# One long scatter in place of 65 fills of empty slots, placed ahead of the last group, and fewer constant matmuls ahead of both expert phases

### What is the reference?

```python
h = tok(x)                       # batch norm, 3x3 depthwise conv, 64x64 linear
h = concat([cls_tok, h], axis=1)
h = h + attn(layernorm(h))       # causal, scores times 0.99**(i - j), no softmax
xf = layernorm(h)                # T rows
logits = xf @ Wr + br            # 64 experts
topk_logits, topk_idx = top_k(logits, 2)
gates = softmax(topk_logits, axis=1)
out = 0
for e in range(64):
    y = relu(xf @ W1[e] + b1[e]) @ W2[e] + b2[e]
    out = out + combine[:, e:e + 1] * y      # combine holds the two gates of a row
h = h + out
```

### What was edited?

All 65 fills become one indirect DMA on GpSimd: partition e holds 64 empty rows in a row (64 x 71 floats), and its target is the slot where list e ends. The block of empty rows is written by GpSimd in the image buffer, free from group 8 on, ahead of group 10's scatters. The targets, one on each partition, are picked from the row of counts by a product with the identity and a sum along the row, two VectorE instructions more than before. The scatter is issued ahead of the last group's eight. TensorE's constant matmuls between the phases fall from 18, 6 and 8 to 14 and 2 ahead of the first expert phase, and the last batch ahead of the second falls from 4 to 1.

```diff
--- before.py
+++ after.py
@@ -97,7 +97,8 @@
 K_BASE = K_BLK + TK
 K_PRIOR = K_BASE + EXT
 K_EPS = K_PRIOR + TILES * TILES
-K_COLS = K_EPS + 1
+K_PBASE = K_EPS + 1
+K_COLS = K_PBASE + 1
 assert K_COLS >= W
 
 
@@ -123,6 +124,7 @@
     tile = np.arange(TILES)
     k[:, K_PRIOR:K_PRIOR + TILES * TILES] = (tile[None, :] < tile[:, None]).reshape(1, -1)
     k[:, K_EPS] = EPS
+    k[:EXT, K_PBASE] = k[0, K_BASE:K_BASE + EXT]
     return k.astype(np.float32)
 
 
@@ -226,7 +228,8 @@
         tbl_f = sb("tbl_f", [P, 3, TK])
         tbl_i = sb("tbl_i", [P, 5, TK], I32)
         tbl_row = sb("tbl_row", [1, 5, P * TK], I32)
-        pad_row = sb("pad_row", [1, EXT], I32)
+        pad_f = sb("pad_f", [P, 1])
+        pad_at = sb("pad_at", [P, 1], U32)
         ext = sb("ext", [P, 3, EXT])
         half_at = sb("half_at", [P, 5, TK, EXT2])
         parts = sb("parts", [P, 8, EXT2])
@@ -237,6 +240,7 @@
         spare_at = sb("spare_at", [P, 3, SPARES, E])
 
         spare = img[:, :, :, :].rearrange("p a b c -> p (a b c)")
+        pad_rows = spare[0:EXT, 0:HALF * ROW0].rearrange("p (n c) -> p n c", c=ROW0)
         at = [0]
 
         def reuse(n):
@@ -275,7 +279,8 @@
         bias_ok = sem("bias_ok")
         img_ok = sem("img_ok")
         filled = sem("filled")
-        filled_pool = sem("filled_pool")
+        pads_set = sem("pads_set")
+        padded = sem("padded")
         filled1 = sem("filled1")
         weights_in = sem("weights_in")
         cls_step = sem("cls_step")
@@ -354,7 +359,7 @@
         b_sent = [sem(f"b_sent{r}") for r in range(RING)]
 
         POS, LN, SQ, TAIL, ROWS = 5, 4, TILES + 1, 2, 3
-        PADS = 10 + SPARES
+        PADS = 12 + SPARES
         TBL = PADS + 25
         SETUP_V = 5 + PASSES
 
@@ -440,24 +445,6 @@
             eng.wait_ge(cls_step, max(CLS.index(n) for n in names) + 1)
 
 
-        PADS_SP, PADS_ACT = 28, 56
-
-        def pad_extents(eng, lo, hi, done):
-
-            at_once = 8
-            regs = [eng.alloc_register(f"pad{lo}_{k}") for k in range(at_once)]
-
-            def pad(at, n):
-                eng.load(regs[0:n], pad_row[0:1, bass.ds(at, n)])
-                for k in range(n):
-                    first = eng.snap(regs[k], min_val=0, max_val=SLOTS - HALF)
-                    eng.dma_start(slots[bass.ds(first, HALF)], empty[0:HALF, 0:ROW0]).then_inc(done, 16)
-            if hi - lo >= at_once:
-                with eng.Fori(0, (hi - lo) // at_once) as n:
-                    pad(n * at_once + lo, at_once)
-            if (hi - lo) % at_once:
-                pad(hi - (hi - lo) % at_once, (hi - lo) % at_once)
-
         block = ctx.enter_context(nc.Block())
 
 
@@ -491,11 +478,8 @@
             sp.wait_ge(s_conv, 2 * GROUPS)
             sp.dma_start(wall[:], experts).then_inc(weights_in, 16)
 
-            sp.wait_ge(s_tbl, PADS)
-            pad_extents(sp, 0, PADS_SP, filled)
-
-            sp.wait_ge(filled, 16 * (PADS_ACT + 1))
-            sp.wait_ge(filled_pool, 16 * (EXT - PADS_ACT))
+            sp.wait_ge(filled, 16)
+            sp.wait_ge(padded, 16)
             sp.wait_ge(filled1, 16)
             sp.wait_ge(cls_sent, 16)
             for p in range(HOMES):
@@ -561,16 +545,30 @@
             nc.gpsimd.indirect_dma_start(slots, bass.IndirectOffsetOnAxis(cposi[0:B, 0:1], 0),
                                          crow[0:B, :], None).then_inc(cls_sent, 16)
 
+            def pad_ends():
+
+                pool.wait_ge(s_tbl, PADS)
+                pool.wait_ge(pads_set, 3)
+
+                nc.gpsimd.indirect_dma_start(
+                    slots, bass.IndirectOffsetOnAxis(pad_at[0:EXT, 0:1], 0),
+                    pad_rows.rearrange("p n c -> p (n c)"), None).then_inc(padded, 16)
+
             for g in range(GROUPS):
+                if g == GPP + 2:
+                    pool.wait_ge(s_conv, 2 * GPP)
+                    pool.memset(pad_rows, 0.0).then_inc(pads_set, 1)
+                    pool.wait_ge(pads_set, 1)
+                    pool.memset(pad_rows[:, :, DEST:DEST + 1], FAR).then_inc(pads_set, 1)
+                    pool.memset(pad_rows[:, :, RANK1:RANK1 + 1], FAR).then_inc(pads_set, 1)
+                if g == GROUPS - 1:
+                    pad_ends()
                 pool.wait_ge(s_rows, ROWS * (g + 1))
                 pool.wait_ge(s_pos, POS * (g + 1))
                 for t in range(TILES):
                     nc.gpsimd.indirect_dma_start(
                         slots, bass.IndirectOffsetOnAxis(posi[home(g)][:, t:t + 1], 0),
                         rows[home(g)][:, t, :], None).then_inc(s_sent[home(g)], 16)
-            pool.wait_ge(s_tbl, PADS)
-            pad_extents(pool, PADS_ACT, EXT, filled_pool)
-
             last_slot = pool.alloc_register("last_slot")
             pool.reg_mov(last_slot, SLOTS1 - 1)
             last_out = pool.alloc_register("last_out")
@@ -778,14 +776,12 @@
                     pe.matmul(ps_turn[:, :], ident, kc[:, 0:W], start=True, stop=True)
             pe.wait_ge(s_hn2T, GROUPS)
             pe.wait_ge(s_pos, POS * GROUPS)
-            keep_busy(18)
+            keep_busy(14)
             pe.wait_ge(tbl_in_row, 16)
             for p in range(HOMES):
                 pe.wait_ge(s_sent[p], GROUPS // HOMES * TILES * 16)
-            keep_busy(6)
-            pe.wait_ge(filled, 16 * (PADS_ACT + 1))
-            pe.wait_ge(filled_pool, 16 * (EXT - PADS_ACT))
-            keep_busy(8)
+            pe.wait_ge(padded, 16)
+            keep_busy(2)
 
             def turn_unit(arrived, count_of, turned, copied):
                 def turn(n, r):
@@ -840,7 +836,7 @@
             keep_busy(4)
             for r in range(RING):
                 pe.wait_ge(a_sent[r], LAPS * UB * 16)
-            keep_busy(4)
+            keep_busy(1)
             units(pe, (0, turn_unit(b_in, arrived_b, b_turn, b_xT)), (1, hidden_b), (2, outs_b))
 
 
@@ -999,6 +995,7 @@
                 v.wait_ge(s_tbl, n)
             count, rounded, halves = (ext[:, k, :] for k in range(3))
             size, ends, starts, shift, owner, first = (parts[:, k, :] for k in range(6))
+            pad_own = parts[:, 6, 0:EXT]
             mine_of, used_of, owner_of = (spare_at[:, k] for k in range(3))
             ext_base = kc[:, K_BASE:K_BASE + EXT]
             cnt0, cnt1 = cnt[:, 0:E], cnt[:, E:K2 * E]
@@ -1028,7 +1025,11 @@
                 b(6 + SPARES)
                 v.tensor_reduce(owner[:, E:EXT], owner_of, AX.X, ALU.add).then_inc(s_tbl, 1)
                 b(8 + SPARES)
-                v.tensor_tensor(pad_row[:], count[0:1, :], ext_base[0:1, :], ALU.add).then_inc(s_tbl, 1)
+                v.tensor_tensor(pad_own, count, kc[:, K_ID:K_ID + EXT], ALU.mult).then_inc(s_tbl, 1)
+                b(10 + SPARES)
+                v.tensor_reduce(pad_f[:], pad_own, AX.X, ALU.add).then_inc(s_tbl, 1)
+                b(11 + SPARES)
+                v.tensor_scalar(pad_at[:], pad_f[:], kc[:, K_PBASE:K_PBASE + 1], None, ALU.add).then_inc(s_tbl, 1)
 
             def picked(g):
                 v.wait_ge(s_pos, POS * g + 1)
@@ -1507,16 +1508,11 @@
             pipeline((2, square2), (0, h_bias), (1, v_tokens), (0, h_back), (1, q_back), 
                      (2, hn2_back), (0, square1), (2, hn2_keep), (0, keys), (0, hn_back), (0, rest_of_images))
 
-            act.wait_ge(s_tbl, PADS)
-            pad_extents(act, PADS_SP, PADS_SP + 8, filled)
-
             act.wait_ge(s_tbl, TBL)
             act.dma_start(tbl_dram[0:3].rearrange("a p k -> p a k"), tbl_i[:, 0:3, :]).then_inc(tbl_out, 16)
-            pad_extents(act, PADS_SP + 8, PADS_SP + 12, filled)
             act.wait_ge(tbl_out, 16)
             act.dma_start(tbl_row[:, 0:3], tbl_dram[0:3].rearrange("a p k -> a (p k)").unsqueeze(0)
                           ).then_inc(tbl_in_row, 16)
-            pad_extents(act, PADS_SP + 12, PADS_ACT, filled)
 
             def residual_unit(n, r):
                 act.wait_ge(a_in[r], arrived_a(n))
```

### What does the profiler show before the change?

The page is one execution under the profiler, slowest core; times in us unless marked ns, Lnnn a source line. Parts: engine busy times, 40 slices in busy tenths (PEclk is TensorE's granted clock), DMA queues, the critical chain, the costliest instruction groups (busy, mean ns, idle before and its releaser), DMA issues.

```text
span 830.9 us, 18587 instructions
## 1 busy us (share of the span) xinstructions
PE 686.2 (83%) x5072; PEld 460.0 (55%) x5072; DVE 593.4 (71%) x2296; ACT 435.5 (52%) x1518; POOL 464.1 (56%) x462
## 2 busy tenths in 40 slices
PE   2499999999999962879988777988799999999930
PEld 1245665566556652337756555755367777777620
DVE  5236899998999987616777778888357877778720
ACT  4357655656565621029867766674145555555500
POOL 0000445555455445804777777666717777777775
PEclk9889999999999985899999999899899999999975
DMA  8312499960000530222333333221042222222200
GB/s 261 91 27 53 129 186 174 162 100 20 16 20 19 201 139 16 58 47 65 88 80 80 77 71 77 70 63 29 2 112 78 77 80 75 74 75 75 77 20 0
DMA packets 90016, 65.68 MB, mean 79 GB/s; under 512 B 39481, under 2 KB 81380, under 8 KB 89684
## 3 DMA queue, kind: packets, MB, share of 16 engines
q1 hardware_dynamic: 72642, 46.35, 26.6%
q0 software_dynamic: 14656, 17.92, 7.5%
q10 hardware_dynamic: 2642, 0.52, 0.3%
HBM read 30.33 MB, written 33.24 MB: 77 GB/s over the span
## 4 chain that ended last, share of the span: by engine, by line
PE 36%; DVE 24%; ACT 12%; issue 10%; POOL 10%; DVEq 3%; ACTq 2%; DMA 1%; SPq 1%; POOLq 0%
PE ps_turn L778 10%; ACT norms L1456 6%; POOL second_rows L584 6%; POOL out L593 4%; PE ps_k L815 4%; PE ps_q L815 4%; DVE img L1363 3%; PE ps_conv L640 3%; DVE posf L1040 2%; PE ps_q L694 2%; DVE pick L1035 2%; PE ps_conv L798 1%; DVE img L1370 1%; PE ps_q L686 1%; PE ps_v L829 1%
## 5 line engine op out<-in xcount | busy, mean ns | idle before, releaser
L568 POOL DMA_INDIRECT slot_rows<-rows,posi x128 | 142.6, 1114 | 177.3 <-DVE rows L1048 141.3
L778 PE MATMUL ps_turn<-kc 128*128 128x512 f32 x416 | 219.4, 628 | 13.2 <-DMA slot_rows<-empty 5.2
L584 POOL DMA_INDIRECT second_rows<-img,ydst x160 | 159.1, 994 | 88.0 <-issue 45.7
L593 POOL DMA_INDIRECT out<-img,ydst x160 | 156.5, 978 | 66.5 <-issue 45.7
L1363 DVE SCALAR_TENSOR_TENSOR img<-b2s,img 64x64 f32<-64x64 f32 (+1 forms) x544 | 148.3, 283 | 61.0 <-issue 32.0
L1563 ACT COPY work<-wall 128x192 f32 x216 | 58.8, 349 | 76.6 <-issue 57.3
L778 PEld LDWEIGHTS ps_turn<-kc 128*128 128x128 f32 x416 | 69.9, 200 | 39.5 <-issue 33.3
L1456 ACT ACTIVATE norms<-norms 128x64 f32<-128x64 f32 x256 | 61.6, 243 | 45.4 <-DVE norms L1083 45.4
L1525 ACT ACTIVATE img<-img 128x64 f32<-128x64 f32 x160 | 56.8, 427 | 0.0
L1456 ACT ACTIVATION_READ_ACCUMULATOR norms<-norms 128x1 f32 x256 | 48.2, 188 | 0.0
L640 PE MATMUL ps_conv<-img,wtap 128*64 128x512 f32 x192 | 47.1, 643 | 0.4 <-issue 0.4
(11 more groups left out here) (249 smaller groups left out, 1396.0 us busy)
## 6 DMA issues: line engine op xcount, KB each, us to landing
second_rows<-empty SPq DMA_DIRECT2D x1, 10800.0 KB, 84.8
img<-second_rows SPq DMA_DIRECT2D x40, 270.0 KB, 2.9
wall<-experts SPq DMA_DIRECT2D x1, 6144.0 KB, 19.4
img<-slot_rows SPq DMA_DIRECT2D x96, 35.5 KB
second_rows<-img,ydst POOLq DMA_INDIRECT x160, 2.4
out<-img,ydst POOLq DMA_INDIRECT x160
img<-slot_rows SPq DMA_DIRECT2D x128, 17.8 KB
work<-x SPq DMA_DIRECT2D x4, 512.0 KB, 5.8
```

Of the source, the lines that this page charges most:

```text
L568: nc.gpsimd.indirect_dma_start(slots, bass.IndirectOffsetOnAxis(posi[home(g)][:, t:t + 1], 0), rows[home(g)][:, t, :], None).then_inc(s_se ...
L584: nc.gpsimd.indirect_dma_start(slots1, bass.IndirectOffsetOnAxis(ydst[r][:, k:k + 1], 0), xin[r][:, k, :], None, bounds_check=last_slot, o ...
L593: nc.gpsimd.indirect_dma_start(out_rows, bass.IndirectOffsetOnAxis(ydst[r][:, k:k + 1], 0), xin[r][:, k, ACC:ROW1], None, bounds_check=las ...
L778: pe.matmul(ps_turn[:, :], ident, kc[:, 0:W], start=True, stop=True)
```

### How fast was the old version?

| | |
|---|---|
| time, median of 3 runs | 833.18 us (833.02 to 833.5) |
| the profiled execution's own time | 832.6 us |
| its span | 830.9 us |
| busy share of the span: PE, DVE, ACT, POOL | 83%, 71%, 52%, 56% |
| granted TensorE clock, mean | 0.937 |
| granted clock in 330 to 340, 340 to 360, 360 to 400 us | 0.51, 1.00, 0.96 |
| fills (slot_rows<-empty) queued by SyncE, ScalarE, GpSimd | 28, 28, 9 |
| loads of the second expert phase, issue to landing | 2.9 us |

### Did it help?

Faster: a run takes 1.6% less time than it did.

The changed kernel takes 819.42 us (median of 4 runs, 818.33 to 822.61) against 833.34 us before (833.02 to 833.77). The ratio, taken between the means of the runs, is 0.9839, 95% interval 0.981 to 0.9868, or about 13.4 us less (the medians differ by 13.9). The profiled execution took 820.28 us, its span is 818.3 us, against 832.6 and 830.9 before.

A forecast was written before the change was run, and what follows sets the result against it. Between the token phase and the first expert phase a chain of fills, not an engine, was taken as the bound. Gains of 13.5 and 0.7 us less 1.0 us sum to 13.2 us, forecasting 820.0 us, between 816.5 and 826.5.

The forecast's parts named there:

- The last rows: End of the token phase: the last scatter begins at about 350.3 us and its rows land near 353.5.
- The distance from release to the first data: Ahead of the first expert phase: kept at 4.5 us, which gives first data at 358.0 us.
- The loss of ScalarE's lead: Start of the first expert phase: ScalarE, no longer ahead, holds the first copies by about 1 us.
- 13.5 us earlier in effect: First expert phase: effective gain at the first unit's start, with ScalarE holding the first copies by about 1 us.
- about 5 us from issue to landing: Scatter of 65 rows ahead of the last group: about 5 us, from near 341, done before 353.5 even at half rate.
- Fewer constants ahead of the second expert phase: Between the expert phases: a quarter of the constant matmuls leaves the load to decide, near 606.7 us, for 1.3 us.
- a lower clock: Ahead of the second expert phase: may take half of the 1.3 us gained there; 0.7 us enters the sum.
- The zeroing on GpSimd and the two VectorE steps: Token phase: this added work costs perhaps 1 us.
- the sum: Whole kernel: 13.5 + 0.7 - 1.0 = 13.2 us less, for a time of 820.0 us.

### Why was the prediction right?

The kernel was forecast at 820.0 us and took 819.42. The main cause is as forecast. Before, the first loads of the first expert phase waited for 65 separate fills of empty slots. SyncE and ScalarE issued 28 of them each, one after another, and GpSimd 9. The last ones came from ScalarE's queue, which issued them until 362.9 us. From the timeline of the kernel before:

```profile
338.91 22.37 SPq L454 DMA_DIRECT2D slot_rows<-empty  x28
...
351.08 11.85 ACTq L454 DMA_DIRECT2D slot_rows<-empty  x16
```

The share of the DMA engines' time in use was only 0.20 to 0.35 meanwhile: the issuing queues, at 0.7 to 0.8 us for a fill, were the limit, not the bytes. With one scatter of 65 long rows on GpSimd the release (the end of the last wait ahead of the first loads) came at 352.53 us instead of 364.24, and the first unit's transposes on TensorE at 357.20 instead of 372.65. Both parts ahead of the first phase are needed: with the long scatter but the old 32 constant matmuls (filler work for TensorE whose results nobody reads) the kernel took 0.9932 of the time before (TensorE was busy with them until 367.9 us), with the few constants but the 65 fills 0.9964, with both 0.9839.

Point by point:

- The last rows were forecast to land near 353.5 us. They released the loads at 352.53. Their scatter began at 350.07 as reckoned (350.3), but it landed in 2.2 us, where the forecast had allowed 3.2 without giving a source: 1 us too much.
- The distance from release to the first data was carried over from before as 4.5 us; it was 4.65.
- Before, the data of the first two units lay ready while TensorE was still busy with constants, and ScalarE and VectorE were ahead of it. The loss of ScalarE's lead was put at about 1 us. From the first transposes to the first scatter of results it took 12.61 us instead of 11.08, so 1.5 us. The three other kernels in which TensorE waits for the first data show the same, 12.4 to 12.6 us, and the one with the long run of constants has 11.05. But ScalarE is only a part of it: its first copy of the transposes began 1.42 us behind them instead of 0.64, 0.8 us more. The forecast left out that the next units' loads now decide too: the second unit's transposes waited for their data and came 3.0 us behind the first unit's instead of 1.3, the third unit's 6.7 us instead of 4.35. In the trace the chain of what ended last runs over SyncE's loads of the second unit and VectorE's work on it, not over ScalarE's copy.
- The first unit was to start 13.5 us earlier in effect, and with 1 us lost in the token phase the first scatter of results 12.5 us earlier. It began 13.92 us earlier (383.73 to 369.81).
- The long scatter was put at about 5 us from issue to landing. This term was mis-sized: it landed after 10.0 us, and after 8.6 us with nothing behind it. The forecast could bear about 12 us there, so the size cost nothing where it stands. What it did, and what the forecast did not see, is slow another transfer down: the table of blocks took 5.1 us instead of 2.8 on its way out to DRAM, so it now arrives back together with the last rows. With the long scatter behind the last group's rows instead, the table was left alone (3.1 us) but the release came only at 358.45 us; that kernel took 0.9906 of the time before, so the place ahead of the group is worth about 5.6 us.
- The Trainium skill, DMA: Bandwidth & Descriptors, section Anatomy of one DMA, fits a DMA issued from GpSimd as 2.0 us plus its bytes over 436e3 per us, an estimate of 4.7 us for these 1.18 MB. The measurement decides, and it is 8.6 us even with nothing issued behind it: the DMA share fell from 0.98 to 0.75 and 0.44 over the 6 us of the transfer, so the 16 engines were not full to its end. The same page of the Trainium skill, section Queues, rings and completion order, says that each DMA engine takes packets in turn from the queues that have work. The traces show the small transfer lengthened beside the long rows, which agrees; they don't show the order of the packets.
- Fewer constants ahead of the second expert phase were to bring 0.7 us. In the trace they did not: the stretch from the last scatter of the first phase to the first of the second took 19.5 us instead of 19.0. The transposes began 2.2 us sooner after the release, but TensorE ran at half clock for 8.2 us from the release on instead of 3.1. The forecast had let a lower clock take half of the gain; it took more than all of it. With four constants put back the stretch took 20.5 us in one trace, at 6.1 us of half clock, and the kernel 0.9828 of the time before against 0.9839. These times are uncertain by 2.4 us each, so a gain or a loss of 0.7 us can't be seen in them.
- The zeroing on GpSimd and the two VectorE steps were put at 1 us. They cost nothing that shows: the 3.90 us of zeroing fall into a wait of about 5.5 us between two groups, and the long scatter was issued at 339.30, sooner than the last group's first scatter before (339.79).

That the sum was right within 1 us is partly luck, since small terms missed in opposite directions. Too pessimistic were 1 us for the token phase and 1 us for the landing of the last rows; too optimistic were 0.5 us for the start of the first phase and 1.2 us ahead of the second, where 0.7 were to be won and 0.5 were lost. In the first phase the trace has 0.84 us more from its first to its last scatter. The other kernels have 216.6 to 218.6 us for the same stretch, so that is within its spread.

### What carries over to other kernels?

Many small transfers that wait for one number cost an issue each. Made into one indirect transfer with long rows, they cost one issue, if their contents are alike and a table of targets can be had on the partitions. Put such a long transfer ahead of work that has to be issued anyway, so that its landing is hidden, and look which small transfer on the same engines it slows down. When a wait gets shorter, shorten in the same step the filler work that was queued for the longer wait: here neither of the two alone brought half of what both brought. Ahead of the second phase it paid nothing that could be measured: with fewer constants TensorE stayed longer at half clock in the traces, so look at the granted clock before filler work is taken out.

### What was unexpected of the hardware?

GpSimd took 0.94 us to issue 65 rows of 18 KB, as long as for 128 rows of 284 bytes (0.96 us): the length of the rows does not show in its time. From issue to landing the same scatter took 10.0, 10.9 and 11.0 us with eight others behind it, and 8.6 us with none. A table of 4.5 KB took 5.1, 6.1 and 6.0 us beside it, and 2.8 and 3.1 us without it. After a wait of 2.9 to 5.4 us for the last scatters of the first phase, TensorE came back at half clock in five of six traces and at full clock in one, and the length of the wait does not sort them: 2.93 us ended at 0.50 and 3.30 us at 1.00. The half clock then lasted 3.1 and 6.1 us with four constants queued ahead of the first transposes, and 7.8 to 9.8 us with one.
